# Causal masking by key moved from TensorE to GpSimd, keys grouped so that one mask fits all cores, and a new order of the work

## The diff under test

- The key rows of a core are shifted, so that every group of four ends with the core's own token. The first 0 to 3 rows (by core) repeat token 0; a column `valid` makes their values and their ones zero, so that they count for nothing. The mask by query (`mask_q`) is now the same for all cores.
- The product with `mask_k` in `scores_by_key` is gone, and with it `mask_k` and its load. After the exponential, GpSimd writes zero over the masked probabilities (`clip`, an `affine_select` for each diagonal tile), and `values_product` of such a chunk waits for it.
- Scores by key and probabilities stay in the order (block, head, query) in which the queries are stacked, with contiguous operands; the order is turned when ScalarE copies the attention output.
- The first four projections use four PSUM banks instead of two.
- `keep_warm` runs 5, 13 and 0 products behind the first three transposed tiles instead of 5, 6 and 2, and 3 instead of 6 at the end of the second layer norm.
- Nearly all slots of the order table are other ones. `AFTER_A`, the slot from which two more banks serve phase B, is 25 instead of 23.

```diff
-AFTER_A = 23
+AFTER_A = 25
...
+    "clip": (26, 27, 30, 30, 30, 31, 31, 31, 31, 33, 33, 35, 44, 44, 44, 47, 49, 49, 53, 53, 54, 55, 55, 55),
...
-    "w_full": (39, 56, 63, 63, 65),
-    "w_high": (50, 51, 58, 58, 62),
-    "w_low": (63, 65, 65, 65, 70),
+    "w_full": (28, 28, 56, 61, 61),
+    "w_high": (35, 44, 51, 63, 63),
+    "w_low": (41, 48, 55, 57, 57),
...
-            return buf[:, c * LHS_RING * P:(c + 1) * LHS_RING * P:SHARE]
+            return buf[:, c * LHS_RING * P + SHARE - 1:(c + 1) * LHS_RING * P:SHARE]
...
         def proj_bank(i):
-            return 2 + i % 2 if i <= HALF else 2
+            return 2 + i if i < HALF else 2
...
+        CLIPPED = [j for j, (u, parts) in enumerate(chunks) if parts[-1][0] >= BLOCKS * unit(u)[0]]
...
-        WARM_START, WARM_TILES, WARM_NORM, WARM_SPLIT = 17, (5, 6, 2), 14, 6
+        WARM_START, WARM_TILES, WARM_NORM, WARM_SPLIT = 17, (5, 13, 0), 14, 3
...
+                    if i == 0:
+                        pool.wait_ge(rope_dma, 16)
+                        pool.tensor_copy(v_part(0, HD, 1), valid.unsqueeze(1).broadcast_to([P, KV_HEADS, 1])
+                                         ).then_inc(pool_consts, 1)
...
+            def clip(k):
+
+                j = CLIPPED[k]
+                u, parts = chunks[j]
+                pool.wait_ge(b_exp, j + 1)
+                for kb, _, before in parts:
+                    if kb >= BLOCKS * unit(u)[0]:
+                        diagonal = probs[j % 4][:, before:before + REP * STEP].rearrange("p (h q) -> p h q", h=REP)
+                        last = pool.affine_select(out=diagonal, in_=diagonal, compare_op=ALU.is_ge, fill=0.0,
+                                                  base=SHARE - 1, pattern=[[0, REP], [SHARE, STEP]],
+                                                  channel_multiplier=-1)
+                last.then_inc(b_clip, 1)
...
-                    n = REP * (P - skip)
-                    dst = bank(3 + j % 2, n, before)
-                    diagonal = kb >= KEY_TILES // OWN_TILES * qt
-                    mm = pe.matmul(dst.rearrange("p (h b q) -> p h b q", h=REP, q=STEP),
-                                   k_stack[:, g * T + kb * P:g * T + (kb + 1) * P],
-                                   by_block(q_stack[u]).rearrange("p b h q -> p h b q")[:, :, skip // STEP:, :],
-                                   start=True, stop=not diagonal)
-                    if diagonal:
-                        mm = pe.matmul(dst.rearrange("p (h q) -> p h q", h=REP)[:, :, 0:STEP], ident_bf[:],
-                                       mask_k[:].rearrange("p (h q) -> p h q", h=REP), start=False, stop=True)
+                    mm = pe.matmul(bank(3 + j % 2, REP * (P - skip), before),
+                                   k_stack[:, g * T + kb * P:g * T + (kb + 1) * P], q_stack[u][:, REP * skip:],
+                                   start=True, stop=True)
                 mm.then_inc(b_by_key, 1)
...
-                pe.wait_ge(b_exp, j + 1)
+                if j == 0:
+                    pe.wait_ge(pool_consts, 15)
+                if j in CLIPPED:
+                    pe.wait_ge(b_clip, CLIPPED.index(j) + 1)
+                else:
+                    pe.wait_ge(b_exp, j + 1)
...
-        keys = (SHARE * np.arange(T // SHARE)[:, None] + np.array([r] + [n for n in range(SHARE) if n != r])).reshape(T)
+        repeated = SHARE - 1 - r
+        keys = np.maximum(np.arange(T) - repeated, 0)
+        valid = np.ones((P, 1), np.float32)
+        valid[:repeated] = 0
```

More of the change, by code:

```diff
@@ L58 @@
 EARLY_ITEMS = 2
-AFTER_A = 23
+AFTER_A = 25
 EARLY = ((0, 0), (0, 1), (1, 0), (1, 1), (0, 2))
 AT = {
[L62 to L67, removed]
-    "early": (0, 0),
[L69 to L99, removed]
[3 rows of a table removed]
-    "c_at": (60, 68, 69, 70),
-    "c_at_hi": (56, 58, 59, 59),
-    "c_at_lo": (63, 67, 67, 68),
@@ new lines @@
+    "stats": (2, 2, 2, 4, 6, 10, 10, 13),
+    "deviation": (0, 2, 2, 3, 4, 10, 13, 17),
+    "xn": (2, 2, 3, 4, 12, 15, 15, 19),
+    "xt": (0, 0, 0, 2, 3, 4, 5, 8),
+    "xt_hi": (3, 3, 4, 8, 15, 16, 19, 20),
+    "xt_lo": (2, 4, 5, 7, 12, 14, 18, 24),
+    "early": (0, 0),
+    "projection": (0, 0, 2, 2, 2, 4, 6, 8, 12, 14),
+    "v": (11, 11, 11, 13, 18, 20, 22, 24),
+    "rope": (8, 9, 11, 11, 12, 15, 20, 26, 28, 29),
+    "rotated": (5, 5, 10, 13, 13, 21, 23, 24, 26, 27),
+    "k_hi": (11, 14, 16, 17, 22, 23, 25, 27),
@@ new lines @@
+    "k_lo": (7, 13, 15, 18, 23, 26, 26, 29),
+    "k_transposed": (4, 4, 6, 7, 13, 16, 18, 24),
+    "k_stacked": (17, 19, 20, 20, 25, 27, 31, 39),
+    "q_hi": (18, 18, 27, 28),
+    "q_lo": (17, 22, 28, 28),
+    "q_transposed": (6, 9, 21, 25),
+    "q_stacked_even": (21, 22, 31, 32),
+    "q_stacked_odd": (21, 27, 34, 38),
+    "w_kv_hi": (2, 2, 2, 2),
+    "w_q_hi": (4, 4, 6, 6),
+    "w_kv_lo": (4, 4, 4, 4),
+    "w_q_lo": (5, 5, 6, 8),
+    "piece": (8, 9, 9, 13, 15, 15, 17, 19, 20, 23, 23, 25, 26, 27, 27, 29, 30, 30, 32, 32, 34, 35, 38, 42, 44,
+        46, 46, 46, 48, 48, 48, 49, 50, 51, 53, 53, 54, 54, 54, 55),
@@ new lines @@
+    "row_max": (25, 26, 26, 28, 29, 31, 31, 32, 32, 34, 36, 38, 38, 38, 40, 40, 40, 40, 42, 42, 42, 43, 44, 44,
+        44, 45, 46, 46, 48, 48, 48, 48, 50, 55, 57, 57, 57, 61, 61, 61),
+    "max_parts": (23, 27, 29, 30, 31, 42, 46, 52),
+    "max_transposed": (13, 20, 25, 27, 37, 50, 53, 59),
+    "max_stacked": (24, 29, 35, 39, 43, 46, 51, 56),
+    "out_sb": (36, 40, 42, 44, 52, 55, 63, 63),
+    "out_ps": (36, 36, 51, 51, 57, 66, 68, 69),
+    "scaled": (44, 44, 56, 57, 63, 64, 64, 64),
+    "neg_max": (42, 47, 53, 61),
@@ new lines @@
+    "key": (14, 14, 20, 23, 25, 26, 29, 30, 31, 33, 36, 37, 44, 44, 47, 48, 49, 49, 50, 51, 51, 52, 52, 53, 53,
+        54, 54, 55, 55, 57, 59, 60, 63, 63, 65, 65, 67, 67, 68, 68),
+    "exp": (25, 25, 28, 31, 34, 37, 39, 39, 40, 42, 42, 44, 44, 44, 44, 44, 45, 45, 45, 46, 46, 48, 48, 50, 50,
+        53, 53, 55, 55, 55, 55, 56, 56, 56, 60, 60, 60, 60, 60, 62),
+    "clip": (26, 27, 30, 30, 30, 31, 31, 31, 31, 33, 33, 35, 44, 44, 44, 47, 49, 49, 53, 53, 54, 55, 55, 55),
+    "pv": (19, 26, 26, 29, 29, 30, 36, 36, 36, 42, 47, 47, 49, 49, 49, 49, 50, 50, 52, 52, 52, 53, 53, 53, 56,
+        56, 56, 60, 60, 60, 63, 63, 66, 66, 67, 67, 68, 68, 68, 68),
@@ L106 @@
+    "c_at": (54, 68, 69, 70),
+    "c_at_hi": (58, 65, 65, 67),
+    "c_at_lo": (62, 64, 64, 65),
     "c_proj": (69, 70, 70, 70),
-    "c_x": (67, 70),
-    "c_deviation": (66, 70),
-    "c_xn": (70, 70, 70),
+    "c_x": (64, 65),
+    "c_deviation": (62, 63),
+    "c_xn": (65, 66, 68),
     "c_xt": (70, 70, 70),
-    "c_xt_hi": (65, 65, 66),
+    "c_xt_hi": (68, 68, 68),
     "c_xt_lo": (70, 70, 70),
[L113 to L116, removed]
@@ L117, with block_kernel @@
-    "unpack": (26, 34, 35, 36, 47, 61, 62, 63, 63, 63, 69, 69),
-    "w_full": (39, 56, 63, 63, 65),
-    "w_high": (50, 51, 58, 58, 62),
-    "w_low": (63, 65, 65, 65, 70),
+    "c_kept": (67, 69),
+    "wo_hi": (21, 24, 40, 48),
+    "wo_lo": (31, 42, 55, 55),
+    "pack": (14, 24, 40, 54),
+    "unpack": (15, 16, 21, 24, 46, 46, 52, 55, 61, 61, 61, 61),
+    "w_full": (28, 28, 56, 61, 61),
+    "w_high": (35, 44, 51, 63, 63),
+    "w_low": (41, 48, 55, 57, 57),
 }
-def block_kernel(nc, x_own_in, x_keys_in, wq_in, wkv_in, wo_in, rope_in, mask_q_in, mask_k_in, codes_in,
+def block_kernel(nc, x_own_in, x_keys_in, wq_in, wkv_in, wo_in, rope_in, mask_q_in, codes_in,
@@ L141, in block_kernel @@
         ident_bf = sb("ident_bf", P, BF16)
-        mask_q, mask_k = sb("mask_q", BANK, BF16), sb("mask_k", REP * STEP, BF16)
+        mask_q = sb("mask_q", BANK, BF16)
         stats = sb("stats", 2 * 6)
@@ L184, in block_kernel @@
                 w_lo = sb("w_lo", DC * (D + 2 * KV), F32R)
-                rope = sb("rope", ITEMS * ROPE_W)
+                rope = sb("rope", ITEMS * ROPE_W + 1)
+                sb("gap_rope", GAP - 1)
                 by_cos = [sb(f"by_cos{r}", D) for r in range(2)]
@@ L225, in block_kernel @@
         b_q_hi, b_q_parts, b_qt_ps, b_by_query, b_part_max, b_max, b_max_hi, b_max_parts, b_mt_ps, b_mt_sb, \
-            b_by_key, b_exp, b_pv, b_out_sb, b_out_ps, b_inv, b_scaled = sems(
-                "b_", "q_hi q_parts qt_ps by_query part_max max max_hi max_parts mt_ps mt_sb by_key exp pv out_sb "
+            b_by_key, b_exp, b_clip, b_pv, b_out_sb, b_out_ps, b_inv, b_scaled = sems(
+                "b_", "q_hi q_parts qt_ps by_query part_max max max_hi max_parts mt_ps mt_sb by_key exp clip pv out_sb "
                       "out_ps inv scaled")
@@ L267, in rows_of @@
             return (x_own if own else x_keys)[:, n * D:(n + 1) * D]
+        valid = rope[:, ITEMS * ROPE_W:ITEMS * ROPE_W + 1]
         def rope_of(own, n):
@@ L494, in _ @@
             sp.dma_start(mask_q[:], mask_q_in.bitcast(BF16)).then_inc(mask_dma, 16)
-            sp.dma_start(mask_k[:], mask_k_in.bitcast(BF16)).then_inc(mask_dma, 16)
             for q in range(GROUPS):
@@ L607, in phase_b @@
```

(43 more changed lines are left out.)

## What the kernel has to compute

```python
def block(x, wq, wk, wv, wo, gate_p, gate_s, up_p, up_s, down_p, down_s):    # x: 2 x 1024 x 512
    x = x + attention(layernorm(x)) @ wo
    return x + ffn(layernorm(x))

def attention(x):
    q, k = rope(heads(x @ wq, 16)), rope(heads(x @ wk, 4))
    v = heads(x @ wv, 4)
    k, v = repeat(k, 4), repeat(v, 4)
    s = q @ k.T / sqrt(32)
    s = where(triu(ones, k=1), -inf, s)          # a query sees its own and earlier tokens
    return softmax(s) @ v

def ffn(x):
    Wg, Wu, Wd = dequant(gate_p, gate_s), dequant(up_p, up_s), dequant(down_p, down_s)  # 4096 x 512 each
    gate, up = x @ Wg.T, x @ Wu.T
    inter = gelu_tanh(gate) * up
    return inter @ Wd.T
```

## The kernel as it stood

| what | before |
|---|---|
| median of 2 runs | 242.25 us (241.33 to 243.17) |
| time of the profiled execution | 242.55 us |
| span of its slowest core, core 7 | 240.8 us (the cores: 238.3 to 240.8) |
| TensorE busy | 231.2 us (96%) |
| VectorE busy | 186.1 us (77%) |
| ScalarE busy | 165.5 us (69%) |
| GpSimd busy | 170.7 us (71%) |
| granted TensorE clock, by core | 0.99 to 1.00 |

### Its profile

How to read it: one execution, slowest core, us unless ns; L and a number is a source line. 1 busy time by engine, 2 the same in 40 slices (tenths; PEclk the granted TensorE clock), 3 DMA queues, 4 the chain that set the end, 5 groups by cost and what they waited for, 6 DMA issues and landing times.

```text
span 240.8 us, 4624 instructions; the slowest of 8 cores (238.3 to 240.8 us)
## 1 busy us (share of the span) xinstructions
PE 231.2 (96%) x1634; PEld 195.9 (81%) x1634; DVE 186.1 (77%) x351; ACT 165.5 (69%) x253; POOL 170.7 (71%) x162
## 2 busy tenths in 40 slices
PE   8498899999999999999999999999999999999994
PEld 3378889777666657689999999999999999999983
DVE  3369778887867386889999999999999999873332
ACT  2575998885577676487788778877887786663230
POOL 7406886630111805819999999999999999999830
PEclk9989999999999999999999999999999999999998
DMA  6993980000050005033443144314531410000002
GB/s 147 322 308 99 303 303 0 3 3 0 0 177 0 1 3 176 0 83 107 164 174 127 50 174 176 116 63 174 177 127 51 174 44 3 1 0 3 0 0 87
DMA packets 7350, 23.59 MB, mean 98 GB/s; under 512 B 928, under 2 KB 1056, under 8 KB 7072
## 3 DMA queue, kind: packets, MB, share of 16 engines
q1 hardware_dynamic: 7328, 23.30, 29.0%
HBM read 22.77 MB, written 0.52 MB: 97 GB/s over the span
## 4 chain that ended last, share of the span: by engine, by line
PE 36%; POOL 29%; issue 28%; DMA 3%; ACT 1%; DVE 1%; POOLq 1%; SPq 0%; DVEq 0%
POOL gu_lo L584 13%; PE psum L1125 7%; PE psum L1006 7%; POOL act_lo L629 7%; POOL dn_lo L584 6%; PE psum L1100 5%; PE psum L1079 4%; PE psum L990 3%; DMA w_raw<-in_wkv 3%; PE psum L1068 2%; PE psum L1218 1%; PE psum L1023 1%; PE psum L1105 1%; PE psum L1142 1%; PE psum L1151 1%
## 5 line engine op out<-in xcount | busy, mean ns | idle before, releaser
L584 POOL TENSOR_TENSOR gu_lo<-w,gu_hi 128x1024 fp32r<-128x1024 f32 x32 | 76.8, 2435 | 14.4 <-ACT gu_hi L698 14.4
L1006 PE MATMUL psum<-q_stacks,gu_hi 128*128 128x256 f32 x512 | 68.8, 277 | 0.0
L1006 PEld LDWEIGHTS psum<-q_stacks,gu_hi 128*128 128x128 f32 x512 | 64.1, 188 | 1.4 <-issue 0.2
L698 ACT ACTIVATE gu_hi<-w 128x1024 fp32r<-128x1024 f32 x32 | 33.7, 1056 | 12.1 <-DVE w L900 11.4
L584 POOL TENSOR_TENSOR dn_lo<-w,dn_hi 128x1024 fp32r<-128x1024 f32 x16 | 38.9, 2433 | 0.8 <-ACT dn_hi L698 0.8
L1006 PE MATMUL psum<-q_stacks,gu_lo 128*128 128x256 f32 x256 | 39.4, 276 | 0.0
L900 DVE TENSOR_TENSOR w<-values,psum 128x1024 f32<-128x1024 fp8e5 x28 | 34.0, 1214 | 2.2 <-POOL gu_lo L584 1.1
L1006 PEld LDWEIGHTS psum<-q_stacks,gu_lo 128*128 128x128 f32 x256 | 33.8, 188 | 0.0
L713 ACT ACTIVATE probs<-psum 128x512 f32<-128x512 f32 (+1 forms) x40 | 20.9, 551 | 10.9 <-PE psum L1105 6.1
L1218 PE MATMUL psum<-dn_hi,act_hi 128*128 128x512 f32 x64 | 26.5, 413 | 0.2 <-POOL act_lo L629 0.2
L1218 PE MATMUL psum<-dn_hi,act_lo 128*128 128x512 f32 x64 | 25.3, 395 | 0.0
(11 more groups left out here) (122 smaller groups left out, 453.3 us busy)
## 6 DMA issues: line engine op xcount, KB each, us to landing
codes<-in_codes SPq DMA_DIRECT2D x16, 768.0 KB, 5.3
gu_s<-in_gu_scales SPq DMA_DIRECT2D x16, 256.0 KB, 3.3
x_keys<-in_x_keys SPq DMA_DIRECT2D x8, 256.0 KB, 9.2
w_raw<-in_wq SPq DMA_DIRECT2D x1, 1024.0 KB, 11.4
wo_raw<-in_wo SPq DMA_DIRECT2D x1, 1024.0 KB, 7.4
w_raw<-in_wkv SPq DMA_DIRECT2D x1, 512.0 KB, 6.6
x_own<-in_x_own SPq DMA_DIRECT2D x1, 512.0 KB, 9.3
out<-x_own SPq DMA_DIRECT2D x2, 256.0 KB, 2.0
```

The costliest lines, as they stand in the source:

```text
L584: pool.tensor_tensor(low_part_of(q, m), weight_slot(q, m)[:], f32(high_part(q, m)), ALU.subtract).then_inc(w_lo_part, 1)
L698: act.activation(high_part(q, m), weight_slot(q, m)[:], ACT.Copy).then_inc(w_hi_part, 1)
L1006: mm = pe.matmul(dst, lhs(a, c), rhs(b, c), start=k == 0 and c == 0, stop=k == len(passes) - 1 and c == DC - 1)
```

## Expected

TensorE was taken to set the pace between 44 and 92 us. From 242.25 us, 3.2 us for mask products and 0.8 us for the start were subtracted, giving about 238.3 us, with a range of 235.0 to 242.0 us.

## Measured

Faster: a run takes 1.0% less time than it did.

| what | before | after |
|---|---|---|
| median on record | 243.43 us (22 executions) | 240.02 us (23 executions) |
| ratio to before | | 0.9897, 95% interval 0.9874 to 0.992 |
| time of the profiled execution | 242.55 us | 239.83 us |
| span of its slowest core | 240.8 us | 238.1 us |
| spans of its cores | 238.3 to 240.8 us | 237.3 to 238.1 us |

The kernel is about 1% faster.

The account below looks back on a forecast made before the run.

Parts of the forecast that it names:

- What the mask products cost: Between 44 and 92 us, removing 32 mask products saves TensorE 0.04 to 0.14 us each, 1.3 to 4.5 in all; 3.2 taken.
- GpSimd has idle time for the selects, since the values product follows the exponential by some slots: Between 44 and 92 us, GpSimd's 32 selects, an estimated 9.3 us, fit into its idle time.
- The new order was priced as a gain alone: With two extra projection banks, the new order removes some short waits in the first 44 us, 0.8 us.
- The way to a slower kernel that the prediction named: Late selects hold TensorE about 0.3 us at each of 24 masked chunks, 7.2 us; kernel 245.5 us; slower by over 2%: 0.05.
- A select costs 0.292 us: One GpSimd select over 128 columns took 0.292 us; 32 of them were estimated at 9.3 us.
- The start gives 0.8 us: In the first 44 us, two extra projection banks and the new order remove some short waits, 0.8 us.
- The loop of the feed-forward layer only starts earlier: Behind 120 us nothing of the loop changes; it should only start earlier, by the same 4 us.
- The fillers are worth nothing: Five more fillers at the start and three fewer before the feed-forward layer cost nothing, running while TensorE would wait.

## Looking back

### Why the prediction was right or wrong

The prediction said 238.3 us, 4.0 us or 1.6% less, by mask products taken off TensorE (3.2 us) and a somewhat shorter start (0.8 us). The way was right and the size was not: the kernel after took 240.0 us, 0.9897 of before (0.9874 to 0.992). That lies within the stated range of 235.0 to 242.0 us, in part by luck: half of the gain came from TensorE's clock, for which the prediction had no term.

**The main cause of the measured gain is the new order of the start, not the mask.** In it ScalarE writes the first normalized tile before it waits for and splits the first weight chunk. In the old order TensorE had nothing to do meanwhile. On core 7 of the profile before it stood idle for 3.11 us ahead of its first tile, and its granted clock was then 0.50 from 11 to 13 us. After the change the same core had its first tile at 7.2 instead of 9.5 us and kept a clock of 1.00. With that one slot put back the kernel took 243.1 us, 1.0011 of before (0.9967 to 1.0055), and the drops of the clock were back: the whole gain was gone.

The medians of this study break up as follows. Executions of before without a drop of the clock on any core: 241.4 us; all of before: 242.7 us; after: 240.0 us, none with a drop. So 1.3 of the 2.7 us are the drops that no longer happen. The other 1.4 us show in the spans of cores without a drop, 239.2 to 237.8 us. With all edits of the code but in the old order such cores took 238.4 us. So the swap of mask products for selects, with the four banks and the contiguous operands, brought 0.8 us, and the order 0.6 us more. Nearly all of that lies ahead of attention: the first queries are transposed at 29.9 instead of 30.4 us. The start thus gave about 1.9 us and the swap 0.8 us. That the one slot put back took all of it does not make the swap worthless. The slot made the first queries 1.0 us later than even before, and the stretch of attention behind them kept what the swap had saved.

- **What the mask products cost: right.** The prediction priced 32 of them at 3.2 us, between 0.04 and 0.14 us each. Left out of the kernel before, with nothing in their place, they gave 2.8 us, 0.09 each.
- **"GpSimd has idle time for the selects, since the values product follows the exponential by some slots", with nothing charged for their wait: this step failed.** The work fits into its idle time, as said (10.9 us against an estimate of 9.3), but idle time is no slack. A select stands between an exponential and the values product that needs it. The 2.8 us saved became 0.6 us in the stretch from the first queries to the last values product, in either order. With all edits of the code in the old order 2.2 us came back; the values product itself stood still for selects for 1.2 us there and its weight loads for 2.6 us, and how much of the 2.2 us is due to the contiguous operands or the banks is open. In the kernel after the selects gave back an estimated 0.9 us, from a run without them. The net of this term was 0.6 to 0.8 us instead of 3.2 us.
- **The new order was priced as a gain alone: this failed too.** Without any mask the attention stretch takes an estimated 57.1 us in the new order and took 55.8 us in the old. So the new order, with the contiguous operands and banks, gave back the other 1.3 us or so, 0.7 us of it in one wait of TensorE for VectorE's row maxima.
- **The way to a slower kernel that the prediction named was real in kind.** It gave 0.3 us for each of 24 masked chunks, 7.2 us, if the selects came late. At most 2.2 us came back by them in the old order, a third of that, and an estimated 0.9 us in the kernel after.
- **A select costs 0.292 us: right alone, wrong beside VectorE.** The median is 0.308 us, the longest 1.27 us in the kernel after, where it lay beside a VectorE product of two SBUF operands.
- **The start gives 0.8 us: right for a core without a drop (0.6 us), and it missed the larger part.** The prediction had no term for what set the slowest core of the profile before, at 240.8 us, apart from the others. Its clock of 0.99 was in the table, and the page's clock row dips in its first slices; the median over executions carries such a core in 24 of 38 cases, worth 1.5 us between the medians of executions with and without.
- **The loop of the feed-forward layer only starts earlier: right.** From the last values product to the end it took 150.0 us before and 149.9 us after.
- **The fillers are worth nothing: right.** With the old numbers of them the kernel took 240.04 us (4 executions).

Not settled: which of the other slots of the start are needed beside the early tile. Moved forward alone in the old order it gave 242.6 us, 1.0006 of before (0.9974 to 1.0038), with the hole moved behind the second tile. The four projection banks and the contiguous operands were not tried alone.

### What to carry to other kernels

Idle time on an engine prices how much work fits there, not what the work costs when it is put between a producer and a consumer; read how long after the one the other starts. A metric that takes the slowest of eight cores pays for a rare event on any of them, so compare the cores of a profile first, and ask what the odd one did in its first microseconds. In an order tuned as a whole, leaving work out can cost time, so the price of a part is better taken in the order that was made for it.

### What the runs showed of the hardware

- GpSimd's subtraction of two SBUF tensors and VectorE's product of two SBUF tensors (128x1024) did not share time but queued: VectorE's 1.22 us step took 3.39 us when it started 0.37 us into a 2.68 us step of GpSimd, and ended 1.1 us behind that step. The selects feel it too: 0.308 us alone, up to 1.27 and 1.31 us in two kernels.
- Leaving out 10.9 us of GpSimd's work made the kernel 4.1 us slower (244.1 against 240.0 us), by this collision, the 2.8 us wait behind it, and the clock, which then fell in six of eight cores (in core 0 to 0.50 from 85 to 90 us).
- The early clock drop followed 3.11 and 3.32 us of idleness on two cores, but also 1.96 us on a third (with a shorter wait before and behind), while core 5 of before kept its clock behind 2.94 us, and core 4 of the kernel with the weights split first behind 2.34 us. In the kernel without selects the same hole of 2.8 us made the clock fall on six cores, while core 4 kept its own. A drop made the span of its core some 2 us longer (median 241.1 against 239.2 us before).
